# A decoder's MLP phase is interleaved into the last steps of its attention phase

## The diff under test

The attentions and the MLP of layer 1 become one program. The MLP's groups are cut into three parts (h: first product and gelu; t: norm, transposes and split; q: second product and residual). The parts of the first groups are put behind the half steps of the drain, h and t behind self half steps and q behind cross half steps; the remaining groups follow behind the last step. The MLP now shares banks and tiles with the attentions: its first product is written to the four banks of the scores, its second to the bank of the q and k projections, and the gelu's parts lie in tiles that the attentions no longer need; new waits guard these. The weight split moves to steps 8 to 12, the bias product to step 13. The loop over MLP groups is unrolled.

```diff
-        self.product = psum[:, 5, 0:FF // P]
+        self.product = psum[:, 4, 0:FF // P]
...
+    PRODUCT = 13
...
+    m_xc, m_xb = SELF.xc, SELF.qs[:, 0]
+    m_hh, m_hl = SELF.hh[:, 0], SELF.hl[:, 0]
+    gf = by_hidden(w_mlp.w1_raw[:].rearrange("p k n -> p (k n)"))
...
+    H, O = SP, QK
...
+    def mlp_parts(i, a):
+
+        k = 2 * (i - NP) + (1 if a.cross else 0)
+        return {-1: (None, 0, None), 0: (0, 1, None), 1: (None, None, 0), 2: (1, 2, None), 3: (None, None, 1),
+                4: (2, 3, None), 5: (None, None, 2), 6: (3, 4, None)}.get(k)
+
+    def mlp_rest():
+
+        for q in range(3, NG):
+            yield q + 1 if q + 1 < NG else None, q + 2 if q + 2 < NG else None, q
...
-            if i == NP:
+            if i == 8:
                 act.wait_ge(w_mlp.loaded, 16 * len(w_mlp.loads))
-            if NP <= i < NP + 4:
-                raw, hi, _, scale = w_mlp.pieces[i - NP]
+            if 8 <= i < 12:
+                raw, hi, _, scale = w_mlp.pieces[i - 8]
                 split_high(nc, raw, hi, scale).then_inc(w_mlp.high, 1)
...
+            if i == PRODUCT:
+                dve.wait_ge(w_mlp.multiplied, 1)
+                nc.vector.tensor_tensor(bias_h[:], w_mlp.product, bias_h[:], ALU.add).then_inc(s_mbf, 1)
...
-            if i == NP + 1:
+            if i == PRODUCT:
 
                 pe.wait_ge(w_mlp.loaded, 16 * len(w_mlp.loads))
-                pe.wait_ge(CROSS.done["hl"], NP)
-                for m in range(FF // P):
+                pe.wait_ge(CROSS.done["qs"], 2 * count(i - 1))
+                pe.wait_ge(CROSS.done["kz"], count(i))
+                for m in range(M):
...
+            if i > PRODUCT:
+                pe.wait_ge(s_mbf, 1)
+            wait(pe, s_res, made["out"])
...
             if j == 0:
+                wait(pe, s_g, M * made["hidden"])
...
         for i in range(FIRST, LAST + 1):
             for stage in halves(i):
...
                 half(i, *stage)
+                if mlp_parts(i, stage[0]) is not None:
...
+                    mlp(*mlp_parts(i, stage[0]))
             after(i)
+        for groups in mlp_rest():
+            mlp(*groups)
```

More of the change, by code:

```diff
@@ L840, in split_low, with layer1 @@
     return nc.vector.scalar_tensor_tensor(lo, raw, scale, hi.bitcast(F32), ALU.mult, ALU.subtract)
-def layer1_attentions(nc, sb, psum, sem, block, ctx, cross_mask, w, w_mlp, x1):
+def layer1(nc, sb, psum, sem, block, ctx, cross_mask, w, w_mlp, x1, out):
     SELF = Attention("self", sb, sem, False)
@@ L886, in layer1_attentions, with by_hidden @@
     FIRST, LAST = -1, NP + 3
+    PRODUCT = 13
+    NG, GT, M = NP // 2, 2 * TOK, FF // P
+    w1_hi, w1_lo, w2_hi, w2_lo, bias_h, bias_m = (w_mlp.w1_hi, w_mlp.w1_lo, w_mlp.w2_hi, w_mlp.w2_lo, w_mlp.bias1,
+                                                  w_mlp.bias2)
+    def by_hidden(ap):
+        return ap.rearrange("p (m t) -> p m t", t=GT)
+    m_bnst, m_mv = sb("mlp_bnst", [P, 2, 6], F32), sb("mlp_mv", [P, 2, 2], F32)
+    m_veps, m_rstd = sb("mlp_veps", [P, 2], F32), sb("mlp_rstd", [P, 2], F32)
@@ new lines, in layer1, with parts, flat, gh @@
+    m_xc, m_xb = SELF.xc, SELF.qs[:, 0]
+    m_hh, m_hl = SELF.hh[:, 0], SELF.hl[:, 0]
+    gf = by_hidden(w_mlp.w1_raw[:].rearrange("p k n -> p (k n)"))
+    def parts(q, m, even, odd):
+        other_set = q > 1 and q % 2 == 0
+        first, second = odd if other_set else even
+        size = 4 if other_set else 6
+        return (by_hidden(first)[:, m:m + 2] if m < size else by_hidden(second)[:, m - size:m - size + 2])
+    def flat(ap):
+        return ap.rearrange("p k n -> p (k n)")
+    def gh(q, m):
+        return parts(q, m, (flat(wqkv_hi[:]), flat(SELF.hh[:, 1])), (flat(ctxh[:].rearrange("p a k t -> p (a k) t")),
+                                                                   flat(wkv_hi[:])))
@@ new lines, in gl @@
+    def gl(q, m):
+        return parts(q, m, (flat(wqkv_lo[:]), flat(SELF.hl[:, 1])), (flat(ctxl[:].rearrange("p a k t -> p (a k) t")),
+                                                                   flat(wkv_lo[:])))
+    res = SELF.pT[:].rearrange("p a g t -> p (a g t)").rearrange("p (a i s) -> p a i s", a=2, i=2)
+    H, O = SP, QK
+    s_mbn, s_mmv, s_mveps, s_mrstd, s_mxc = (sem("mlp_bn"), sem("mlp_mean_var"), sem("mlp_var_eps"),
+                                             sem("mlp_rstd_done"), sem("mlp_centred"))
@@ new lines, in layer1 @@
+    s_mt, s_mhh, s_mhl, s_h, s_g = (sem("mlp_transposed"), sem("mlp_high"), sem("mlp_low"), sem("mlp_hidden"),
+                                    sem("mlp_gelu_done"))
+    s_gh, s_gl, s_mxb, s_o, s_res = (sem("gelu_high"), sem("gelu_low"), sem("mlp_residual"), sem("mlp_out"),
+                                     sem("mlp_summed"))
+    s_mbf, s_out = sem("bias1_folded"), [sem("stored0"), sem("stored1")]
+    def mlp_parts(i, a):
+        k = 2 * (i - NP) + (1 if a.cross else 0)
+        return {-1: (None, 0, None), 0: (0, 1, None), 1: (None, None, 0), 2: (1, 2, None), 3: (None, None, 1),
+                4: (2, 3, None), 5: (None, None, 2), 6: (3, 4, None)}.get(k)
@@ L955, in _ @@
             load_mask(p)
+        for q in range(NG):
+            sp.wait_ge(s_res, q + 1)
+            sp.dma_start(out[q * 4:q * 4 + 4].rearrange("(i n) c s -> (n c) i s", n=2), res[:, q % 2]
+                         ).then_inc(s_out[q % 2], 16)
+        for par in range(2):
+            sp.wait_ge(s_out[par], 16 * NG // 2)
     @block.gpsimd
@@ L1013, in half, with mlp @@
                                         ).then_inc(done["xb"], 1)
+        def mlp(h, t, q):
+            if t is not None:
+                n = t
+                pool.wait_ge(s_mveps, n + 1)
+                wait(pool, s_mxc, 2 * n)
+                nc.gpsimd.tensor_tensor(m_rstd[:], m_veps[:], neghalf[:].broadcast_to([P, 2]), ALU.pow
+                                        ).then_inc(s_mrstd, 1)
+            if q is not None:
+                if q == 0:
+                    pool.wait_ge(SELF.done["s"], NP - 2)
+                wait(pool, s_res, q)
+                pool.wait_ge(CROSS.done["x"], 2 * q + 2)
+                nc.gpsimd.tensor_tensor(m_xb, x1[:, q * 2:q * 2 + 2], bc(bias_m[:], 1, 2), ALU.add).then_inc(s_mxb, 1)
         for i in range(FIRST, LAST + 1):
@@ L1117, in half, with mlp @@
                 exp(o, sm, 0)
+        def mlp(h, t, q):
+            if h is not None:
+                n = h
+                if n == 0:
+                    act.wait_ge(s_mbf, 1)
+                    act.wait_ge(w_mlp.low, len(w_mlp.pieces))
+                    act.wait_ge(SELF.done["v"], NP)
+                if n == 2:
+                    act.wait_ge(CROSS.done["v"], NP)
+                for m in range(M):
+                    if m % 2 == 0:
+                        act.wait_ge(s_h, 4 * n + m // 2 + 1)
+                    if m == 0:
+                        wait(act, s_gl, 4 * n)
+                    nc.scalar.activation(gf[:, m], H[:, m // 2, m % 2 * GT:(m % 2 + 1) * GT], ACT.Gelu_apprx_tanh,
+                                         bias=bias_h[:, m:m + 1]).then_inc(s_g, 1)
+                    if m % 2 == 1:
+                        act.wait_ge(s_g, 8 * n + m + 1)
+                        wait(act, s_o, 2 if n == 1 else 2 * (n - 1))
+                        nc.scalar.copy(gh(n, m - 1), gf[:, m - 1:m + 1]).then_inc(s_gh, 1)
+            if t is not None:
+                n = t
+                if n == 0:
+                    act.wait_ge(SELF.done["v"], NP - 2)
+                act.wait_ge(s_mt, n + 1)
+                wait(act, s_h, 4 * n)
+                nc.scalar.copy(m_hh.rearrange("p k t -> p (k t)"), T).then_inc(s_mhh, 1)
         for i in range(FIRST, LAST + 1):
@@ L1151, in after @@
                                             ).then_inc(s_bof, 1)
-            if NP <= i < NP + 4:
-                raw, hi, lo, scale = w_mlp.pieces[i - NP]
-                dve.wait_ge(w_mlp.high, i - NP + 1)
+            if i == PRODUCT:
+                dve.wait_ge(w_mlp.multiplied, 1)
+                nc.vector.tensor_tensor(bias_h[:], w_mlp.product, bias_h[:], ALU.add).then_inc(s_mbf, 1)
+            if 9 <= i < 13:
+                raw, hi, lo, scale = w_mlp.pieces[i - 9]
+                dve.wait_ge(w_mlp.high, i - 8)
                 split_low(nc, raw, hi, lo, scale).then_inc(w_mlp.low, 1)
@@ L1259, in half, with mlp @@
                                             bc(bc(mask[:], 1, 2 * G), 1, 2), ALU.mult).then_inc(done["masked"], 1)
+        def mlp(h, t, q):
+            if t is not None:
+                mlp_norm(t)
+            if h is not None:
+                n = h
+                if n == 0:
+                    dve.wait_ge(SELF.done["v"], NP)
+                if n == 2:
+                    dve.wait_ge(CROSS.done["v"], NP)
+                for k in range(4):
+                    dve.wait_ge(s_gh, 4 * n + k + 1)
+                    wait(dve, s_o, 2 if n == 1 else 2 * (n - 1))
```

(176 more changed lines are left out.)

## What the kernel has to compute

```python
ln_out = layernorm(hidden_states, ln1_s, ln1_b)
...
x = hidden_states + attn_out                      # self-attention, 16 heads
ln_out = layernorm(x, ln2_s, ln2_b)
...
x = x + cross_out                                 # cross-attention, 16 heads
ln_out = layernorm(x, ln3_s, ln3_b)               # per token, width 256
mlp_out = gelu(ln_out @ w1 + b1) @ w2 + b2        # w1: 256 x 1024, w2: 1024 x 256
return x + mlp_out
```

## Where the time went without the edit

| what | value |
|---|---|
| time, median of 3 runs (range) | 861.31 us (860.65 to 862.63) |
| the profiled execution's own time, and its span | 861.37 us, 859.6 us |
| mean granted TensorE clock of the span | 0.948 |
| PE busy | 780.4 us (91%) |
| DVE / ACT / POOL busy | 552.8 us (64%) / 480.6 us (56%) / 368.1 us (43%) |
| all wide matmuls of the MLP's first product (three lines, 384) | 37.9 + 37.5 + 37.4 us |
| all of its second product (three lines, 384) | 36.5 + 36.0 + 35.9 us |

### Its profile

How to read it: one execution, slowest core, us unless ns; L and a number is a source line. 1 busy time by engine, 2 the same in 40 slices (tenths; PEclk the granted TensorE clock), 3 DMA queues, 4 the chain that set the end, 5 groups by cost and what they waited for, 6 DMA issues and landing times. The chain is left out here.

```text
span 859.6 us, 28553 instructions
## 1 busy us (share of the span) xinstructions
PE 780.4 (91%) x11300; PEld 676.2 (79%) x11300; DVE 552.8 (64%) x1173; ACT 480.6 (56%) x955; POOL 368.1 (43%) x506
## 2 busy tenths in 40 slices
PE   4899999999999999999983589999999987489997
PEld 3588888888888888888873578888888776379997
DVE  2677777777777777677634467877777754345552
ACT  2355555555555555555433367878787764264452
POOL 3222344332334333334233367878787854112111
PEclk9999999999999999999995789999999987579999
DMA  7111110011110011100003000000000000000001
GB/s 190 39 34 34 34 34 7 29 34 34 33 33 9 27 34 34 33 9 10 3 21 105 13 16 4 18 16 17 4 18 16 6 3 2 1 1 26 23 14 37
DMA packets 31745, 22.69 MB, mean 26 GB/s; under 512 B 13776, under 2 KB 30800, under 8 KB 31632
## 3 DMA queue, kind: packets, MB, share of 16 engines
q1 hardware_dynamic: 28992, 20.51, 8.3%
q10 hardware_dynamic: 2640, 0.53, 0.3%
HBM read 18.67 MB, written 2.10 MB: 24 GB/s over the span
## 5 line engine op out<-in xcount | busy, mean ns | idle before, releaser
L415 DVE TENSOR_REDUCE nmax<-banks 128x4 f32<-128x1024 f32 x128 | 156.5, 1223 | 63.8 <-PE banks L533 63.7
L330 ACT ACTIVATE pt<-banks 128x1024 f32<-128x1024 f32 x128 | 131.1, 1024 | 114.3 <-PE banks L574 114.3
L590 PE MATMUL banks<-vw,pt 128*64 128x65 f32 x4096 | 147.6, 225 | 0.0
L590 PEld LDWEIGHTS banks<-vw,pt 128*64 128x64 f32 x4096 | 129.8, 138 | 17.2 <-ACT pt L330 0.2
L568 PE MATMUL banks<-qh,ch 64*128 64x256 f32 x512 | 91.6, 330 | 0.5 <-ACT pt L330 0.2
L568 PEld LDWEIGHTS banks<-qh,ch 64*128 64x128 f32 x512 | 53.8, 185 | 34.0 <-issue 30.8
L574 PE MATMUL banks<-nm,first_row 64*128 64x256 f32 x512 | 78.7, 279 | 0.0
L572 PE MATMUL banks<-ql,ch 64*128 64x256 f32 x512 | 78.5, 279 | 0.0
L570 PE MATMUL banks<-qh,cl 64*128 64x256 f32 x512 | 78.4, 278 | 0.0
L316 ACT ACTIVATE qh<-banks,qbias 128x512 fp32r<-128x512 f32 x64 | 44.0, 688 | 58.3 <-PE banks L521 58.3
L230 POOL TENSOR_TENSOR rstd<-veps,neghalf 128x2 f32<-128x2 f32 x16 | 11.2, 702 | 151.4 <-DVE veps L399 151.4
(11 more groups left out here) (250 smaller groups left out, 2181.8 us busy)
## 6 DMA issues: line engine op xcount, KB each, us to landing
xd<-in_x SPq DMA_DIRECT2D x32, 128.0 KB, 2.8
cd<-in_ctx SPq DMA_DIRECT2D x32, 128.0 KB, 2.8
xp<-in_x SPq DMA_DIRECT2D x16, 128.0 KB, 2.1
ctx_tokens<-in_ctx SPq DMA_DIRECT2D x16, 128.0 KB, 2.2
w_raw<-in_L_xattn_w SPq DMA_DIRECT2D x2, 1024.0 KB, 6.6
out<-mlp_result SPq DMA_DIRECT2D x8, 256.0 KB, 2.1
nm<-nmaxt SPq DMA_DIRECT2D x64, 4.0 KB
w_qkv_raw<-in_L_xattn_w_qkv SPq DMA_DIRECT2D x1, 768.0 KB, 5.0
```

The costliest lines, as they stand in the source:

```text
L330: nc.scalar.activation(pt[:, slot:slot + 2].rearrange("p e t q -> p e (t q)"), T, ACT.Exp).then_inc(s_exp, 1)
L415: nc.vector.tensor_reduce(out=nmax[:, n, :, j], in_=M.rearrange("p e (t k) -> p e t k", t=QT), op=ALU.max, axis=AX.X, negate=True).then_in ...
L590: last = mm(Y[d % 2][half * 64:half * 64 + 64, at:at + C0 + 1], pt[:, d % 2 * 2 + e, kt, queries:queries + 64], vw[:, p.par, n, kt, 2 * j ...
```

## Expected

It took TensorE to bound the MLP and the chain through all engines the drain. Drain and MLP 26 us less, moved work 8 us more, net 18 us less: 843 us, range 824 to 860 us.

## Timing with the edit

The kernel now needs 1.9% more time.

The changed kernel takes 878.37 us (median of 4 runs, 875.52 to 879.35), the kernel before 861.76 us (860.65 to 862.63): the ratio is 1.0188, 95% interval 1.0161 to 1.0215. It is 16.6 us slower; 18 us less had been forecast. The profiled execution has a span of 876.9 us and a mean granted clock of 0.947, against 859.6 us and 0.948 before.

A forecast was written before the change was run, and what follows sets the result against it.

The forecast's parts named there:

- Drain and MLP together 139 instead of 165 us: Drain plus MLP: matmuls, seven leftover half steps, waits and the last sum and store total 139 us, 26 us less than before.
- MLP at 0.116 us for each matmul, 93 us: MLP on TensorE: 800 matmuls and transposes in 8 groups at the full-clock 0.116 us each, about 93 us.
- Seven half steps of 4.5 us and seven waits of 1.5 us, 41 us: Drain: seven emptier half steps take 31 us; waits for gelu, split or result behind each of seven parts take 10 us.
- The 6.05 us that it took for a full half step: Attentions: one full half step takes 6.05 us; the seven left over are mostly emptier, 4.5 us each.
- 4.5 us for the end: End of the kernel: the MLP's last sum and store take 4.5 us.
- I add 8 us for the moved work: Full attention steps: the moved weight split and bias product add 8 us, where TensorE is busy 8.36 of 10 us.
- the 3.8 and 5.3 us that the prediction itself names: Moved work: two VectorE pieces of the weight split take 3.8 us, the bias product 5.3 us at lowered clock.
- The strongest way to a slower kernel: the clock stays at half, about 880 us: Mixed drain steps: clock stays at half, seven parts take 11.1 instead of 5.6 us each; chance of slower 0.10.

## Looking back

### Why the prediction was wrong

**The main cause.** The kernel got slower because of two costs, each shown alone, while the gain that was to pay for them did not come. Moving the MLP's weight split and bias product from the drain into full attention steps costs 7.7 us, with an interval of 4 to 14 us (the kernel before with that alone took 868.57 for 860.84 us). Mixing gelu with the attentions' exponentials makes ScalarE change its function table seven times instead of once, which costs 10.5 us (with Exp in place of Gelu the changed kernel took 867.86 for 878.37 us). Together 18.2 us, against 16.6 us measured; with the first so loosely known, that they add up this well is partly luck. Filling the drain with the MLP's parts saved nothing: with the whole MLP behind the drain, and all else as changed, the kernel took 869.64 us, 8.7 us less than interleaved, and the same within 2 us as interleaved without table changes.

**"Drain and MLP together 139 instead of 165 us".** This step failed. From the same residual sum of the attentions to the end the profiled executions take 167.8 us before and 170.1 us after. Two terms of the sum were too small:

- MLP at 0.116 us for each matmul, 93 us. The seven first and second products in the drain (48 matmuls each) take 6.0 to 8.0 us instead of 5.6, 50.9 us together where 39 were counted, most at a lowered clock (0.67 from 780 to 800 us). That the clock would stay at its higher level was assumed, not read.
- Seven half steps of 4.5 us and seven waits of 1.5 us, 41 us. On TensorE the stretches between parts are 6.4, 10.1, 5.4, 8.4, 3.1, 8.1 and 3.1 us, 45 us, and two more waits of 6.2 and 3.2 us stand ahead of the first transposes and of the fifth group's first product, 54 us in all. TensorE's first transposes of the MLP stand behind a half step and wait 6.2 us for a normalisation that VectorE starts only when that half step is done:

```profile
716.11 1.12 PE L1693 MATMUL banks<-ident,self_xc 128*128 128x128 f32 x4 [6.20 <-DVE self_xc L1428]
```

The prediction did say that parts and half steps hardly overlap, since each engine works in its own order; it still booked a gain of 26 us. Some 10 us of it came from the half steps, at 4.5 us each; with the split and the product moved out and nothing put in, these same seven take 45.5 us, 6.5 us each. (The 6.05 us that it took for a full half step lie where the drain begins; in full steps the kernel before needs 14.4 us for two.) The other 16 us came from the MLP: 93 us and 4.5 us for the end, where it had taken 113.1 us from the attentions' last sum, with 7.7 us up to its first wide matmul and a clock of 0.53 from 750 to 760 us. No step of the prediction says why these should go.

What the runs show is that a part between two half steps adds its own length: in the drain the parts cost 42.4 us, and behind it they had taken 44.0 us (the interleaved kernel with Exp against the one with the whole MLP behind the drain). Within a half step TensorE waits for ScalarE and VectorE (0.92 to 2.6 us at a time), and a part behind the half step does not run in these waits; those of the next half step come after it. With the second products placed inside the self half steps, at these waits, the same work took 6.5 us less. That supports the reading; part of it goes with a higher clock, and that kernel still took 871.85 us, no less than with no part in the drain.

**"I add 8 us for the moved work".** The direction was right, the size not. The full steps grew by 14.9 us: 7.4 us over the steps of the split, 7.0 us for the product. Its matmuls take 4.38 us by themselves, its sum then holds up the next projections for 0.46 us, and the clock is at 0.50 from 678 to 682 us, where it was 1.00 before. The 8 us lie below the sum of the 3.8 and 5.3 us that the prediction itself names; two further pieces of the split on VectorE (3.9 us) and four on ScalarE (1.14 us for one with a scale) it left out. The split stood ahead of casts that TensorE waits for, so no slack was there. With the move alone, 9.2 us came back in the drain, which the sum had counted within its gain.

**Table changes.** They were in no term, and no reason was given for that. The trace before shows one load of 1.28 us in this stretch, hidden behind the first product; that Exp and Gelu would alternate in the drain was to be read from the diff, and at seven loads it was, by the medians, the larger of the two costs. The Trainium skill, page "ScalarE: Activation LUTs", section "Table sets: the hidden batching unit", has the rule: group activations by table set and finish one set before the next. The runs agree: with all gelus behind the last Exp, the whole MLP standing behind the drain, the kernel takes 8.7 us less than interleaved.

**"The strongest way to a slower kernel: the clock stays at half, about 880 us".** The time came out close, the mechanism did not, so that closeness is luck. Over the mixed drain the mean granted clock was 0.80, and over the drain before the change 0.68. With no part in the drain it was as low from 720 to 780 us (0.71, 0.59 and 0.69 in windows of 20 us). A lowered clock explains why the parts took longer than 5.6 us, not why the kernel lost against the one before.

### What to carry to other kernels

Work put between two steps of a chain added nearly its full length here (42.4 of 44.0 us), as every engine ran in program order; to overlap, its instructions have to stand inside the step, at the places where that engine waits (here TensorE's wait for the high and low part of the attention output, `cross_yh` and `cross_yl`). That gave 6.5 us back, part of it by the clock; no run here has both this placing and no table changes, so whether the two together beat the kernel before stays open. Before mixing two phases, list the ScalarE functions of both: each round trip between Exp and Gelu cost here two loads of 1.28 us, most of them on the chain. And a small job moved out of an emptying pipeline into full steps is not hidden by an average of 70 to 80% busy; what counts is which instruction stands behind it in that engine's order, and who waits for that one.

### What the runs showed of the hardware

The clock can fall within the full steps. In the step where TensorE waits 1.5 us for the first split on VectorE, the changed kernel kept its clock. Windows of it (the third figure from the end is the granted clock):

```profile
616.00:620.00 4.00, 3.46 (x77) 2.67 (x75) 3.97 (x9) 3.32 (x9) 2.80 (x5) 1.00 0.00 0
620.00:624.00 4.00, 3.92 (x35) 3.68 (x34) 2.48 (x8) 2.54 (x9) 3.38 (x5) 1.00 0.01 4
```

Windows of the kernel with no part in the drain, whose instructions there are the same:

```profile
616.00:620.00 4.00, 4.00 (x57) 3.38 (x63) 2.57 (x6) 1.98 (x8) 2.34 (x3) 0.50 0.00 0
620.00:624.00 4.00, 4.00 (x45) 3.67 (x33) 2.80 (x7) 2.16 (x7) 2.38 (x2) 0.50 0.01 4
```

The eight microseconds at 0.50 cost this execution 4.1 us: its residual sum ahead of the step is 0.8 us earlier than that of the changed kernel (615.03 for 615.83), the next one 3.3 us later (626.72 for 623.47). The profiled executions with Exp and with the second product inside show the same fall (0.50 from 620 to 624 us) and lose the same 4.1 us there; the one with the moved work alone kept 1.00. That is why the stretches here are taken between two marks, the same residual sums of the attentions, and it may be part of why the runs of one kernel lie up to 7 us apart. One execution of each kernel was profiled, so whether the kernel or the execution decides stays open.

Behind the moved bias product the clock fell in every profiled execution that had it there. TensorE had worked on 32 matmuls of one column for 4.38 us. Windows of the changed kernel:

```profile
678.00:682.00 4.00, 3.54 (x17) 3.48 (x17) 0.75 (x3) 0.98 (x4) 0.22 (x1) 0.50 0.00 0
682.00:686.00 4.00, 3.92 (x24) 3.68 (x23) 1.65 (x6) 2.10 (x6) 0.84 (x3) 0.69 0.00 0
```

The kernel before, at the same time:

```profile
678.00:682.00 4.00, 3.58 (x76) 2.82 (x76) 3.06 (x7) 2.94 (x9) 2.59 (x4) 1.00 0.00 2
```

The step grew by 7.0 us, 2.6 us more than the product's own time; how much of that is the clock's is not told apart.
